# A top-k threshold search moved from VectorE counts to ScalarE sums of signs

## Chip, cores and metric

The kernel runs on one NeuronCore of a Trainium2 chip. The time is the device time of one execution in microseconds, the median of several runs. Engines: PE is TensorE (PEld its weight loads), DVE is VectorE, ACT is ScalarE, POOL is GpSimd, SP is the queue that issues most transfers.

## What is computed

For 32 images of 32 channels and 110 x 110 pixels: a group norm, a 7x7 convolution with dilation 5 to one channel, batch norm and `sigmoid(gelu(y))` as the importance of each pixel; the 192 most important pixels of each image become tokens, go through one attention and feed-forward block, and are written back; the normalised input is the residual. The search for the 192nd largest importance is the part that changes:

```python
imp = jax.nn.sigmoid(jax.nn.gelu(y, approximate=False))
xs = x * imp
flat = imp[:, 0].reshape(B, -1)
_, idx = jax.lax.top_k(flat, K)
idx = jnp.sort(idx, axis=1)
...
tokens = jnp.take_along_axis(xf, idx[:, :, None], axis=1)
...
xf = xf.at[jnp.arange(B)[:, None], idx].set(t2)
```

## The kernel before

Four images make a group (128 partitions: 4 images x 32 channels), and there are eight groups. The whole kernel is one hand-written order: a list of slots, `SLOTS`, from -11 to 368, with 30 slots (`U`) from one group to the next. In each slot every engine runs through its own list of `for g, n in at(s, START, N)` lines; `at` gives the group and step that are due in slot s. The engines work their lists strictly in the order written and meet at semaphores. Several groups are in the works at once: while group g is transposed and convolved, the importance of group g-1 is searched, and groups g-2 and g-3 are in attention and in the way back.

The stages that stand beside the search in a slot:

- `unit_in` (PE line 517, ACT copy `xt` line 812): transposes of the input into a table in memory.
- `conv_part` (PE line 533): the convolution as matmuls of fp32 weights `w_conv`, stored with 128 columns of which 77 are used, against 330 or 220 columns of `X`; `round_copy` on ACT takes 77 rows out of `cv`.
- `unit_back` (PE line 567 into bank `tr`, DVE line 1289 `res`, POOL line 1001 `finish`) and `spread` (PE line 580 `ib`, ACT line 834 `wgt`): the way back.
- attention: `scores` (PE line 651), `least_of` (DVE line 1244, the minimum), `exps` (ACT line 860), `turn` (PE line 664, ACT copy `pt` line 871), `values` (PE line 681, ACT copy `o_t`) and `values_turn` (PE line 688), then `rden` and `o_tok` on DVE. `score_at` says which of the 32 score units fall into which of 30 slots: slots 0, 2, 4, 5, 7, 9, 12, 14, 16, 17, 19 and 21 have two, slots 1, 3, 6, 8, 13, 15, 18 and 20 one, the others none.
- `bn_stats` pieces and `moments` on DVE for the norm of the next images.

The search halves an interval. From slot 40 of a group on, each of 25 slots has one step k: `count` on DVE (line 1088) compares 128 x 379 importances with the threshold and sums the hits of each partition, `count` on PE (line 547) sums over the 32 partitions of an image with the 0/1 matrix `blk` (fp16) into a column of bank `tr`, and `refine` on DVE (lines 1094 and 1097) moves the threshold. `count` on DVE is first in DVE's list, needs nothing from another engine after k = 0, and `refine` stands behind `unit_back` and `least_of`. On PE, `count` stands behind the slot's second `scores` and waits for the count and, because of the shared bank, for the slot's `res` on DVE; behind it come a second convolution part, `values`, and the next slot. On ACT the order in a slot is `unit_in`, first `turn`, first `exps`, `wgt`, second `turn`, second `exps`, `values`, `round_copy`, and the rest. After the search come `find_first`, `find_masks`, `find_ranks`, `find_hot`, the `pick` on PE and `find_index`, one slot after another, and the gather of the tokens. SP's `flat_load` brings the importances of the next group into `flat` when all counts are done.

Of the kernel before, what the change touches and what calls it, by code (L numbers as in the profile page):

```python
# [5 lines left out]
def preact_conv_token_attention(  # L6
# [21 lines left out]
    CW, CBLK = 5 * (H + 15), 7 * (55 * (H + 15) + 5)  # L28
    BASE, TALL = (0, 8, 15, 23), (8, 7, 8, 7)
    EPS = 1e-5  # L30
    TOPK_STEPS = 25

# [8 lines left out]
    with ctx:  # L43
# [29 lines left out]
        ident = take(128, 128)  # L73
        ones = take(128, 128)
        tri = take(H, H)
        blk_f = take(128, 128)
        head_mask = take(128, NB * NH)
        iota_k = take(H, K)
        slot_col = take(HALF, 2)
# [2 lines left out]
        tab_base = take(HALF, 8)  # L82
        imp_base = take(HALF, 8)
        bones_f = take(128, 128)
        blk = sb("blk", [128, 128], fp16)
        bones = sb("bones", [128, 128], bf16)
        zrow = sb("zrow", [H, H])


        w_conv = sb("w_conv", [128, 8, 128])  # L90
        w_small = sb("w_small", [128, KS, KS])
        wq = sb("wq", [128, 128])
        wk = sb("wk", [128, 128])
# [23 lines left out]
        imp = sb("imp", [H, NB, H])  # L117
        flat = sb("flat", [128, FL])
        th = sb("th", [128, 4])
        cnt = sb("cnt", [128, 1], fp16)  # L120
        tsel = sb("tsel", [128, NB])
        junk = sb("junk", [128, 4 * H], bf16)
        tb = sb("tb", [H, NB])
        gt = sb("gt", [H, NB, H], bf16)
# [68 lines left out]
        imp_w = raised("imp_w", 1, 16)  # L193
        flat_in = raised("flat_in", 1, 16)
        imp_in = raised("imp_in", 1, 16)
        cnt_ok = raised("cnt_ok", TOPK_STEPS)
        cnt_sum = raised("cnt_sum", TOPK_STEPS)
        small_rd = raised("small_rd", TOPK_STEPS + 2)
# [64 lines left out]

        LOAD, INTO, MOMENTS, NORMAL = -21, -11, -5, (-3, -2, -1)
        TAPS, SUM, GELU, IMP_OUT, FLAT = (10, 17, 25, 31), (13, 20, 28, 33), 34, 36, 38
        SEARCH, IMP_IN, MASKS, RANKS, PICK, INDEX = 40, 58, 65, 66, 68, 69
        GATHER, REST, SPLIT, PARTS_OUT = 70, 74, (80, 84, 86), 90
        EMBED, SCORES = 84, 88
        MIX, SCATTER, BACK = SCORES + 27, SCORES + 34, SCORES + 40
        IMPB = (BACK - 3, BACK + 1, BACK + 9, BACK + 16)  # L270
# [227 lines left out]
        def _(pe):  # L498
# [21 lines left out]
            def conv_part(g, r, first, last_z):  # L520

                b, q, half = r // 4, r // 2 % 2, r % 2
                m = NB * g + b
                if first == 0:
                    if r:
                        pe.wait_ge(cv_cp, upto(cv_cp, g, r - 1))
                    elif g:
                        pe.wait_ge(cv_cp, upto(cv_cp, g - 1))
                for z in range(first, last_z):
                    blk_in = 2 * q + z  # L530
                    pe.wait_ge(xn_ok, upto(xn_ok, g, 3 * b + blk_in // 2))
                    at0 = BW * blk_in + CUT[0] * half
                    last = mm(cv[:, 0:CUT[half]], w_conv[:, 4 * q + z],  # L533
                              X[:, m % XI, at0:at0 + CUT[half]], start=z == 0, stop=z == 3)
                if last_z == 4:
                    last.then_inc(conv_ok, 1)
# [5 lines left out]
            def count(g, k):  # L542

                for value in backed[-1:]:
                    pe.wait_ge(res_ok, value)
                pe.wait_ge(cnt_ok, upto(cnt_ok, g, k))
                mm(tr[:, COUNT + k:COUNT + k + 1], blk[:], cnt[:], start=True, stop=True).then_inc(cnt_sum, 1)  # L547
                searched.append(upto(small_rd, g, k))

            def unit_back(g, u):  # L550
# [244 lines left out]
        def _(act):  # L795
# [8 lines left out]
            def unit_in(g, u):  # L804
# [6 lines left out]
                bank = tr if g == 0 and u % 2 else xb  # L811
                nc.scalar.copy(xt[0:H, n % 4, :], bank[0:H, :]).then_inc(xt_cp, 1)  # L812

            def round_copy(g, r):
                b, q, half = r // 4, r // 2 % 2, r % 2
                act.wait_ge(conv_ok, upto(conv_ok, g, r))
                if half == 0 and (g or b):
                    act.wait_ge(cv_w[q], upto(cv_w[q], 0, NB * g + b - 1))
                rows = cvr[:, q, :].rearrange("p (r j) -> p r j", j=H + 15)[:, 3 * half:5 if half else 3, 15:H + 15]
                nc.scalar.copy(rows, cv[0:KS * OUT_T, 0:CUT[half]].rearrange("p (r j) -> p r j", j=H)).then_inc(cv_cp, 1)  # L820
# [76 lines left out]
            for s in SLOTS:  # L897
# [16 lines left out]
                for g, n in at(s, SCORES, U):  # L914
                    for k in score_at.get(n, [])[1:2]:
                        exps(g, k)
                for g, n in at(s, SCORES, U):
                    if n in value_at and value_at[n][1] == 0:
                        values(g, value_at[n][0])
# [123 lines left out]
        def _(dve):  # L1043
# [36 lines left out]
                sync()  # L1080
                v.tensor_copy(mom[3 * C:4 * C, m, :], mom[0:C, m, :]).then_inc(var_ok, 1)

            def count(g, k):

                if k == 0:
                    dve.wait_ge(flat_in, upto(flat_in, g))
                    link(v.memset(th[:, 0:1], 0.4375 + 0.5))
                v.tensor_scalar(junk[:, 0:FL], flat[:], th[:, 0:1], None, ALU.is_ge, ALU.add, accum_out=cnt[:]).then_inc(cnt_ok, 1)  # L1088

            def refine(g, k):  # L1090

                dve.wait_ge(cnt_sum, upto(cnt_sum, g, k))
                step = 2.0 ** -(k + 1)
                v.tensor_scalar(th[:, 1:2], tr[:, COUNT + k:COUNT + k + 1], K - 0.5, step, ALU.is_ge, ALU.mult).then_inc(small_rd, 1)
                dve.wait_ge(small_rd, upto(small_rd, g, k))
                if k < TOPK_STEPS - 2:
                    link(v.scalar_tensor_tensor(th[:, 0:1], th[:, 1:2], -step / 2, th[:, 0:1], op0=ALU.add, op1=ALU.add))
                elif k == TOPK_STEPS - 2:
                    link(v.scalar_tensor_tensor(th[:, 2:3], th[:, 1:2], -step, th[:, 0:1], op0=ALU.add, op1=ALU.add))
                    link(v.tensor_scalar(th[:, 0:1], th[:, 2:3], step / 2, None, ALU.add))  # L1100
                else:
                    link(v.tensor_tensor(th[:, 3:4], th[:, 1:2], th[:, 2:3], ALU.add))

            def find_first(g):
                v.tensor_scalar(tsel[:], first_chunk, th[:, 3:4], None, ALU.mult).then_inc(tsel_ok, 1)

            def find_masks(g):

# [200 lines left out]
            for z in range(8):  # L1309
                for s in range(4):  # L1310
                    low = 4 * (z // 4 * 2 + z % 4) + s - OUT_T * (z // 4) - 3
                    t0, t1 = max(0, low), min(OUT_T - 1, low + KS - 1)
                    if t0 <= t1 and 4 * (z // 4 * 2 + z % 4) + s < 2 * OUT_T:
                        q = slice(C * s, C * s + C)
                        taps = w_conv[q, z, 0:KS * OUT_T].rearrange("p (k t) -> p k t", t=OUT_T)
                        post(v.tensor_copy(taps[:, :, t0:t1 + 1], w_small[q, :, t0 - low:t1 - low + 1]))
            post(v.tensor_copy(blk[:], blk_f))
            for b in range(NB):
                post(v.tensor_copy(cs[:, b, 110:112], row_cols))
            sync()  # L1320
# [1 line left out]
            for s in SLOTS:  # L1322
# [4 lines left out]
                if s == 29:  # L1327
# [1 line left out]
                    dve.wait_ge(dve_set, upto(dve_set, 0, 2))  # L1329
                    link(v.tensor_tensor(bn[:, 5:6], bn[:, 1:2], bn[:, 7:8], ALU.mult))  # L1330
                    link(v.tensor_scalar(bn[:, 6:7], bn[:, 6:7], bn[:, 5:6], bn[:, 2:3], ALU.mult, ALU.add))
                for g, n in at(s, SEARCH, TOPK_STEPS):
                    count(g, n)
                for g, n in at(s, BACK, U):
                    unit_back(g, n)
                for g, n in at(s, SCORES, U):
                    for k in score_at.get(n, [])[0:2]:
                        least_of(g, k)
                for g, n in at(s, SEARCH, TOPK_STEPS):
                    refine(g, n)  # L1340
                for g, b, n in images(s, INTO, 6):
                    if g or b:
                        for k in ((0, 1), (2,), (3,), (4,), (5,), (6, 7))[n]:
                            piece(NB * g + b, k)
# [102 lines left out]
```

## Time and profile before

| | |
|---|---|
| median of 3 runs | 1443.58 us (1440.74 to 1449.26) |
| the profiled execution | 1442.07 us, span 1440.2 us |
| granted TensorE clock, mean | 0.873 of 2.4 GHz |
| busy: PE, weight loads | 1053.0 us, 831.5 us |
| busy: DVE | 1019.4 us |
| busy: ACT | 677.0 us |
| busy: POOL | 704.5 us |
| count on DVE (line 1088) | 200 of 600 ns, 120.0 us |
| weight loads of the convolution (line 533) | 1024 of 209 ns, 197.2 us |

Times are busy times of one profiled execution; an instruction is "idle before, <- releaser" when its engine stood still ahead of it, with the instruction that ended that. Matmuls are pipelined, so a group of four is given from the start of the first to the end of the last. A line number is that of the kernel shown above.

### The profile page before, as it was taken

Reading aid. Unit: us, or ns where it says so; the run is one execution under the profiler, and the core shown is the slowest. Engines: PE = TensorE matmul, PEld = TensorE weight load, DVE = VectorE, ACT = ScalarE, POOL = GpSimd, SP = SyncE. Lnnn points to the kernel's source line nnn. Section 1 sums busy time; section 2 is a strip of 40 time slices with the busy share of each in tenths; the row PEclk is TensorE's granted clock in tenths of the full one; section 3 lists DMA queues with packets and bytes.
Section 4 is the critical chain, followed back from the end, with each engine's and each line's share of the span. In section 5 each row is a group of like instructions: output and inputs, shape, how many; then the busy total and the mean of one; then the engine's idle time right before and its main releaser. Section 6 shows DMA issues by size and latency. Waiting matters only on the chain. (4 is left out here: it accounts for less than half of the span.)

```text
span 1440.2 us, 25206 instructions
## 1 busy us (share of the span) xinstructions
PE 1053.0 (73%) x7976; PEld 831.5 (58%) x7976; DVE 1019.4 (71%) x2970; ACT 677.0 (47%) x1538; POOL 704.5 (49%) x957
## 2 busy tenths in 40 slices
PE   1386666687977798778877887789757776768646
PEld 1365444475756676667666775567546565556524
DVE  8344778877787788777878788788778776554533
ACT  1244232254535464556545563556345545656533
POOL 0122213642744276547554674457545655864253
PEclk8699887988999899889988999899978889989855
DMA  9497776754555679567965887566534535446649
GB/s 189 118 270 226 190 206 155 186 134 112 136 145 136 173 208 242 156 180 205 249 173 163 216 234 203 160 175 166 132 107 112 156 81 147 128 117 183 175 146 272
DMA packets 181239, 247.11 MB, mean 172 GB/s; under 512 B 70741, under 2 KB 77141, under 8 KB 181109
## 3 DMA queue, kind: packets, MB, share of 16 engines
q1 hardware_dynamic: 170613, 238.47, 61.0%
q10 hardware_dynamic: 2304, 4.65, 1.5%
q0 software_dynamic: 8192, 2.40, 1.2%
q8 instruction: 65, 1.06, 0.3%
q14 instruction: 65, 0.53, 0.1%
HBM read 123.62 MB, written 121.80 MB: 170 GB/s over the span
## 5 line engine op out<-in xcount | busy, mean ns | idle before, releaser
L860 ACT ACTIVATE pr<-sc,least 96x192 f32<-96x192 f32 x512 | 185.0, 412 | 343.2 <-DVE least L1244 342.5
L1001 POOL TENSOR_SCALAR res<-res,mom 128x440 f32<-128x440 f32 (+1 forms) x256 | 155.5, 609 | 365.1 <-DVE res L1289 359.7
L533 PE MATMUL cv<-X,w_conv 128*128 128x330 f32 (+1 forms) x1024 | 315.4, 434 | 8.8 <-ACT cvr L820 5.4
L651 PE MATMUL sc<-k_t,qm 128*96 128x192 f32 x1024 | 235.5, 357 | 25.9 <-DVE idx L1187 7.7
L533 PEld LDWEIGHTS cv<-X,w_conv 128*128 128x128 f32 x1024 | 197.2, 209 | 51.4 <-ACT cvr L820 19.4
L834 ACT ACTIVATE wgt<-ib,eps_col,mom 128x440 f32<-128x440 f32 (+1 forms) x256 | 175.0, 690 | 104.4 <-PE ib L580 94.3
L1244 DVE TENSOR_REDUCE least<-sc 96x2 f32<-96x384 f32 x256 | 140.1, 550 | 115.6 <-PE sc L651 115.0
L812 ACT COPY xt<-xb 110x512 f32<-110x512 f32 x225 | 132.1, 587 | 176.3 <-PE xb L517 133.5
L517 PE MATMUL xb<-cst,X 128*110 128x128 f32 x900 | 154.5, 299 | 64.1 <-ACT xt L812 43.4
L651 PEld LDWEIGHTS sc<-k_t,qm 128*96 128x96 f32 x1024 | 168.9, 181 | 44.3 <-issue 31.3
L664 PE MATMUL pp<-cst,pr 96*96 96x96 f32 x1024 | 137.9, 259 | 55.8 <-ACT pt L871 53.2
L1289 DVE SCALAR_TENSOR_TENSOR res<-tr,mom,wgt 128x440 f32<-128x440 f32 (+1 forms) x192 | 122.4, 643 | 76.3 <-PE tr L567 65.8
L664 PEld LDWEIGHTS pp<-cst,pr 96*96 96x96 f32 x1024 | 103.3, 132 | 93.8 <-ACT pt L871 67.1
L517 PEld LDWEIGHTS xb<-cst,X 128*110 128x110 f32 x900 | 105.9, 143 | 84.0 <-ACT xt L812 47.0
L1066 DVE BATCH_NORM_STATS2 stats<-X 128x6 f32<-128x458 f32 (+3 forms) x256 | 140.6, 580 | 7.8 <-DMA X<-in_x 3.5
L567 PE MATMUL tr<-cst,rt 110*128 110x110 f32 x720 | 115.1, 289 | 39.4 <-issue 21.4
L956 POOL TENSOR_SCALAR X<-X,mom 128x1100 f32<-128x1100 f32 x96 | 120.4, 1258 | 47.2 <-PE tr L517 35.6
L993 POOL TENSOR_SCALAR qm<-q_t,cst 128x192 f32<-128x192 f32 x256 | 111.1, 445 | 65.3 <-PE sc L651 48.9
L871 ACT COPY pt<-pp 96x384 f32<-96x384 f32 x256 | 122.4, 478 | 17.3 <-PE pp L664 15.6
L1088 DVE TENSOR_SCALAR_CACHE_REDUCE junk<-flat,th 128x379 bf16<-128x379 f32 x200 | 120.0, 600 | 2.2
L547 PE MATMUL tr<-cnt,blk 128*128 128x1 f16 x200 | 34.9, 174 | 116.7 <-DVE junk L1088 63.6
L567 PEld LDWEIGHTS tr<-cst,rt 110*128 110x128 f32 x720 | 86.4, 158 | 51.7 <-issue 40.2
(174 smaller groups left out, 1543.4 us busy)
## 6 DMA issues: line engine op xcount, KB each, us to landing
table<-xt SPq DMA_DIRECT2D x240, 224.0 KB
rt<-table SPq DMA_DIRECT2D x240, 224.0 KB, 4.2
out<-res SPq DMA_DIRECT2D x320, 137.5 KB
X<-in_x SPq DMA_DIRECT2D x58, 412.5 KB, 6.1
X<-in_x SPq DMA_DIRECT2D x58, 343.8 KB, 4.7
conv_rows<-cvr SPq DMA_DIRECT2D x64, 188.0 KB
y<-conv_rows SPq DMA_DIRECT2D x64, 165.4 KB
out<-res SPq DMA_DIRECT2D x64, 68.8 KB
```

Source lines behind the costliest of these rows:

```text
L517: last = nc.tensor.transpose(bank[0:H, 128 * r:128 * r + 128], X[:, (NB * g + b) % XI, H * k:H * k + H], ident)
L533: last = mm(cv[:, 0:CUT[half]], w_conv[:, 4 * q + z], X[:, m % XI, at0:at0 + CUT[half]], start=z == 0, stop=z == 3)
L567: last = nc.tensor.transpose(bank[:, H * r:H * r + H], rt[0:H, n % RT, 128 * r:128 * r + 128], ident[0:H, 0:H])
L651: last = mm(sc[0:HALF, k % 2, K * h:K * h + K], qm[:, 2 * pair + h, HALF * half:HALF * half + HALF], k_t[:], start=True, stop=True)
L664: last = nc.tensor.transpose(pp[0:HALF, HALF * h:HALF * h + HALF], pr[:, unit % 2, 4 * hg + h, HALF * kh:HALF * kh + HALF], ident[0:HALF, ...
L812: nc.scalar.copy(xt[0:H, n % 4, :], bank[0:H, :]).then_inc(xt_cp, 1)
L834: last = A(wgt[:, n % 2, at0:at0 + w], ib[:, at0:at0 + w], ACT.Identity, scale=mom[:, NB * g + b, 2:3], bias=eps_col[:, 1:2])
L860: last = A(pr[:, unit % 2, 2 * pair + h, :], sc[0:HALF, k % 2, K * h:K * h + K], ACT.Exp, scale=-1.0, bias=least[:, k % 2, h:h + 1])
L871: nc.scalar.copy(pt[:, unit % 2, kh, 4 * hg:4 * hg + 4, :], pp[0:HALF, 0:4 * HALF].rearrange("p (h q) -> p h q", q=HALF)).then_inc(pt_cp, 1)
L1001: last = gp.tensor_scalar(v, v, 1.0, mom[:, NB * g + b, 0:1], ALU.mult, ALU.add)
L1066: post(v.bn_stats(stats[0:p, n, :], X[0:p, m % XI, lo:hi]))
L1244: v.tensor_reduce(least[:, k % 2], sc[0:HALF, k % 2, 0:2 * K].rearrange("p (h q) -> p h q", q=K), AX, ALU.min).then_inc(least_ok, 1)
```

## The change

The search takes 26 steps in place of 25. In the first 24, ACT computes Sign(flat - th) over the same 128 x 379 values and sums it in its accumulator; the sum of signs over an image, compared with 2K - (number of values) - 0.5, tells whether the threshold goes up or down, and values that equal the threshold count as half. `refine` on DVE keeps the negative threshold, as ACT's bias. The last two steps are exact counts on DVE (`count` and `settle`), which settle what ties leave open. The sums of signs need fp32: `cnt` becomes fp32, and the sum on PE uses the fp32 constant `blk` in place of an fp16 copy, which goes. `w_conv` is stored with 77 columns, and the convolution's matmuls write 77 rows of `cv`. `find_masks`, `find_ranks` and `find_rest` are one slot later; `pick`, `find_index` and the gather stay where they were. ACT's `count` stands behind the slot's second `exps`.

```diff
-    TOPK_STEPS = 25
+    SIGN_STEPS, EXACT_STEPS = 24, 2
+    TOPK_STEPS = SIGN_STEPS + EXACT_STEPS
...
-        blk_f = take(128, 128)
+        blk = take(128, 128)
...
-        blk = sb("blk", [128, 128], fp16)
...
-        w_conv = sb("w_conv", [128, 8, 128])
+        w_conv = sb("w_conv", [128, 8, KS * OUT_T])
...
-        cnt = sb("cnt", [128, 1], fp16)
+        cnt = sb("cnt", [128, 1])
+        act_junk = sb("act_junk", [128, FL], bf16)
...
-        SEARCH, IMP_IN, MASKS, RANKS, PICK, INDEX = 40, 58, 65, 66, 68, 69
-        GATHER, REST, SPLIT, PARTS_OUT = 70, 74, (80, 84, 86), 90
+        SEARCH, IMP_IN, MASKS, RANKS, PICK, INDEX = 40, 58, 66, 67, 68, 69
+        GATHER, REST, SPLIT, PARTS_OUT = 70, 75, (80, 84, 86), 90
...
-                    last = mm(cv[:, 0:CUT[half]], w_conv[:, 4 * q + z],
+                    last = mm(cv[0:KS * OUT_T, 0:CUT[half]], w_conv[:, 4 * q + z],
...
-                mm(tr[:, COUNT + k:COUNT + k + 1], blk[:], cnt[:], start=True, stop=True).then_inc(cnt_sum, 1)
+                mm(tr[:, COUNT + k:COUNT + k + 1], blk, cnt[:], start=True, stop=True).then_inc(cnt_sum, 1)
...
+            def count(g, k):
+                act.wait_ge(th_ok, upto(th_ok, g, k))
+                if k == 0:
+                    act.wait_ge(flat_in, upto(flat_in, g))
+                A(act_junk[:], flat[:], ACT.Sign, bias=th[:, 0:1], accum_out=cnt[:]).then_inc(cnt_ok, 1)
...
                 for g, n in at(s, SCORES, U):
                     for k in score_at.get(n, [])[1:2]:
                         exps(g, k)
+                for g, n in at(s, SEARCH, SIGN_STEPS):
+                    count(g, n)
...
             def refine(g, k):
                 dve.wait_ge(cnt_sum, upto(cnt_sum, g, k))
                 step = 2.0 ** -(k + 1)
+                v.tensor_scalar(th[:, 1:2], tr[:, COUNT + k:COUNT + k + 1], 2 * K - ALL - 0.5, -step, ALU.is_ge, ALU.mult
+                                ).then_inc(small_rd, 1)
+                dve.wait_ge(small_rd, upto(small_rd, g, k))
+                if k < SIGN_STEPS - 1:
+                    v.scalar_tensor_tensor(th[:, 0:1], th[:, 1:2], step / 2, th[:, 0:1], op0=ALU.add, op1=ALU.add).then_inc(th_ok, 1)
+                else:
+                    link(v.scalar_tensor_tensor(th[:, 2:3], th[:, 1:2], step, th[:, 0:1], op0=ALU.add, op1=ALU.add))
+                    link(v.tensor_scalar(th[:, 2:3], th[:, 2:3], -1.0, None, ALU.mult))
+                    v.tensor_scalar(th[:, 3:4], th[:, 2:3], step, None, ALU.add).then_inc(th_ok, 1)
...
+            def count(g, k):
+                dve.wait_ge(th_ok, upto(th_ok, g, k))
+                v.tensor_scalar(junk[:, 0:FL], flat[:], th[:, 3:4], None, ALU.is_ge, ALU.add, accum_out=cnt[:]).then_inc(cnt_ok, 1)
+
+            def settle(g, k):
...
-                for g, n in at(s, SEARCH, TOPK_STEPS):
-                    count(g, n)
+                for g, n in at(s, SEARCH):
+                    begin(g)
+                for g, n in at(s, SEARCH + SIGN_STEPS, EXACT_STEPS):
+                    count(g, SIGN_STEPS + n)
...
-                for g, n in at(s, SEARCH, TOPK_STEPS):
+                for g, n in at(s, SEARCH, SIGN_STEPS):
                     refine(g, n)
+                for g, n in at(s, SEARCH + SIGN_STEPS, EXACT_STEPS):
+                    settle(g, SIGN_STEPS + n)
```

## Rows read from the trace of the kernel before

**Rows 1.** The page, part 1: share of the span and instructions of each engine
```profile
PE 1053.0 (73%) x7976; PEld 831.5 (58%) x7976; DVE 1019.4 (71%) x2970; ACT 677.0 (47%) x1538; POOL 704.5 (49%) x957
```

**Rows 2.** Waits, whole span: who waited for whom, us in total, times, longest
```profile
ACT pr L860 <- DVE least L1244: 342.5, 193, 8.2
...
PEld tr L547 <- DVE junk L1088: 77.4, 47, 6.3
PEld tr L547 <- DVE res L1289: 67.6, 48, 3.4
```

**Rows 3.** Timeline, PE, double slot: start us, us, line, operation, tiles, count [idle before, releaser]
```profile
680.24 0.82 PE L651 MATMUL sc<-k_t,qm 128*96 128x192 f32 x4
680.89 0.17 PE L547 MATMUL tr<-cnt,blk 128*128 128x1 f16 x1
```

**Rows 4.** Timeline, DVE, the same stretch and the next slot's count
```profile
681.09 0.55 DVE L1244 TENSOR_REDUCE least<-sc 96x2 f32<-96x384 f32 x1 [1.36 <-PE sc L651]
...
682.97 0.60 DVE L1088 TENSOR_SCALAR_CACHE_REDUCE junk<-flat,th 128x379 bf16<-128x379 f32 x1
683.49 0.08 DVE L1088 DVE_READ_ACCUMULATOR junk<-flat,th 128x1 f16 x1
```

**Rows 5.** Timeline, ACT, the same stretch
```profile
681.68 0.73 ACT L860 ACTIVATE pr<-sc,least 96x192 f32<-96x192 f32 x2 [0.22 <-DVE least L1244]
```

**Rows 6.** Timeline, PE and ACT, a slot with one score unit
```profile
684.24 0.17 PE L547 MATMUL tr<-cnt,blk 128*128 128x1 f16 x1
...
685.28 0.71 ACT L834 ACTIVATE wgt<-ib,eps_col,mom 128x440 f32<-128x440 f32 x1
...
685.88 0.47 ACT L871 COPY pt<-pp 96x384 f32<-96x384 f32 x1
```

**Rows 7.** Lines by form, whole span: line, operation, shapes, count, busy us, mean ns
```profile
L547 PE MATMUL tr<-cnt,blk 128*128 128x1 f16 x200 | 34.9, 174 | 116.7 <-DVE junk L1088 63.6 <-DVE res L1289 52.7
...
L547 PEld LDWEIGHTS tr<-cnt,blk 128*128 128x128 f16 x200 | 20.1, 100 | 152.7 <-DVE junk L1088 77.4 <-DVE res L1289 67.6 <-issue 6.8
...
L826 ACT ACT_TABLE_LOAD x8 | 10.3, 1283 | 0.1
...
L892 ACT ACTIVATE hid<-sc,b_col 128x384 f32<-128x384 f32 x8 | 4.7, 587 | 0.3 <-PE sc L723 0.3
...
L587 PEld LDWEIGHTS tr<-tsel,cst 128*110 128x110 f32 x16 | 2.5, 193 | 0.4 <-DVE tsel L1105 0.3
...
L587 PE MATMUL tr<-tsel,cst 128*110 128x4 f32 x16 | 2.4, 219 | 0.0
```

**Rows 8.** Timeline, PE and ACT, slots without scores, and a late one (653)
```profile
653.00 0.18 PE L547 MATMUL tr<-cnt,blk 128*128 128x1 f16 x1 [2.39 <-DVE res L1289]
...
702.04 0.85 PEld L533 LDWEIGHTS cv<-X,w_conv 128*128 128x128 f32 x4 [0.20 <-ACT cvr L820]
702.04 1.38 PE L533 MATMUL cv<-X,w_conv 128*128 128x330 f32 x4
...
703.55 0.18 PE L547 MATMUL tr<-cnt,blk 128*128 128x1 f16 x1
703.64 0.72 ACT L834 ACTIVATE wgt<-ib,eps_col,mom 128x440 f32<-128x440 f32 x1 [1.17 <-PE ib L580]
```

**Rows 9.** Waits of DVE, 480 to 780 us
```profile
DVE res L1289 <- PE tr L567: 9.9, 10, 2.1
```

**Rows 10.** Waits, 181 to 296 us
```profile
PEld tr L547 <- DVE junk L1088: 37.6, 24, 5.7
```

**Rows 11.** Windows: busy us of each engine (instructions), PEclk, DMA share, GB/s
```profile
642.00:690.00 48.00, 42.27 (x390) 36.10 (x381) 37.28 (x123) 29.43 (x76) 33.06 (x45) 0.96 0.85 223
...
1020.00:1080.00 60.00, 37.89 (x229) 29.68 (x229) 44.08 (x120) 24.49 (x57) 25.14 (x38) 0.78 0.43 117
```

More of the change, by code:

```diff
@@ L195, in preact_conv_token_attention @@
         imp_in = raised("imp_in", 1, 16)
+        th_ok = raised("th_ok", TOPK_STEPS)
         cnt_ok = raised("cnt_ok", TOPK_STEPS)
@@ L1081, in moments, with begin @@
                 v.tensor_copy(mom[3 * C:4 * C, m, :], mom[0:C, m, :]).then_inc(var_ok, 1)
[L1083 to L1088, printed above, removed]
+            LOW, ALL = 0.4375, FCH * FL
+            def begin(g):
+                if g:
+                    dve.wait_ge(cnt_sum, upto(cnt_sum, g - 1))
+                v.memset(th[:, 0:1], -(LOW + 0.5)).then_inc(th_ok, 1)
             def refine(g, k):
@@ L1093, in refine @@
                 step = 2.0 ** -(k + 1)
+                v.tensor_scalar(th[:, 1:2], tr[:, COUNT + k:COUNT + k + 1], 2 * K - ALL - 0.5, -step, ALU.is_ge, ALU.mult
[11 more added lines that the diff above has]
+            def settle(g, k):
+                dve.wait_ge(cnt_sum, upto(cnt_sum, g, k))
+                step = 2.0 ** -k
                 v.tensor_scalar(th[:, 1:2], tr[:, COUNT + k:COUNT + k + 1], K - 0.5, step, ALU.is_ge, ALU.mult).then_inc(small_rd, 1)
                 dve.wait_ge(small_rd, upto(small_rd, g, k))
[L1096 to L1102, printed above, removed]
+                link(v.tensor_tensor(th[:, 2:3], th[:, 1:2], th[:, 2:3], ALU.add))
+                if k < TOPK_STEPS - 1:
+                    v.tensor_scalar(th[:, 3:4], th[:, 2:3], step / 2, None, ALU.add).then_inc(th_ok, 1)
             def find_first(g):
-                v.tensor_scalar(tsel[:], first_chunk, th[:, 3:4], None, ALU.mult).then_inc(tsel_ok, 1)
+                v.tensor_scalar(tsel[:], first_chunk, th[:, 2:3], None, ALU.mult).then_inc(tsel_ok, 1)
             def find_masks(g):
@@ L1314, in _ @@
                         q = slice(C * s, C * s + C)
-                        taps = w_conv[q, z, 0:KS * OUT_T].rearrange("p (k t) -> p k t", t=OUT_T)
+                        taps = w_conv[q, z].rearrange("p (k t) -> p k t", t=OUT_T)
                         post(v.tensor_copy(taps[:, :, t0:t1 + 1], w_small[q, :, t0 - low:t1 - low + 1]))
-            post(v.tensor_copy(blk[:], blk_f))
             for b in range(NB):
```

## The prediction

> **What bounds the kernel now.** I read the shares of the engines first [rows 1]: TensorE (PE) and VectorE (DVE) are both near 72% busy, ScalarE (ACT) at 47%. No engine is full over the span, so I read next who waits for whom [rows 2]. ACT's longest wait is for the minima of the scores on DVE (342.5 us in 193 waits): ACT stands behind DVE, not behind its own work. PE's weight loads for the search sum (line 547) wait 77.4 us for the count on DVE and 67.6 us for DVE's back-pass of the same slot, since that sum shares the bank `tr` with it. So in the middle of the kernel DVE hands out the pace, and a slot is a braid PE - DVE - ACT - PE. The third look is therefore one slot in order of time, on each of the three engines, to see what stands directly ahead of the search sum [rows 3 to 6]. A slot with two score units: PE begins the second unit's scores at 680.24 and the search sum at 680.89, with nothing between them [rows 3]; DVE begins that unit's minimum at 681.09 [rows 4]; ACT begins its exponentials at 681.68 and ends them at 682.41 [rows 5]. So today the sum is issued 1.5 us before ACT is through with the exponentials of the slot, and PE goes on.
>
> **Part 1: the count moves from DVE to ACT, behind the exponentials.** In the changed ACT loop `count` stands behind the second exponentials of the slot, and PE's sum stays where it was. ACT and PE work their queues in order. So the sum of step k now waits for a Sign which waits for the last exponentials (or `wgt`, or the copy of the turned attention, whichever is last) of the same slot. What queues behind the waiting sum on PE: the attention values, the next slot's transposes, back-pass, scores and convolution. Behind DVE's wait (`refine`): bn_stats pieces, `rden`/`o_tok`, moments, norms. ACT itself has just been served. All three engines thus meet at one point in each of the 24 sign slots; before, only PE and DVE met, and earlier.
>
> Price of a Sign on 128x379 with a column as bias: the nearest row is the Relu on 128x384 with a column bias, 587 ns [rows 7]. ACT instructions of a row overlap by about 0.1 us (685.28 + 0.71 is 0.11 beyond 685.88 [rows 6]). The read of an accumulator on ACT is not in the trace; DVE's takes 0.08 us [rows 4]; I let it cost 0 to 0.25 us. With the step to PE I take 0.75 us from the end of ACT's previous work to the start of the sum; bounds 0.55 and 1.0.
>
> The delay of a step is then (ACT's end of the slot's work) + 0.75 - (start of the sum today):
> - two score units: 682.41 + 0.75 - 680.89 = 2.27 us [rows 3, 5];
> - one score unit: behind the exponentials come `wgt` and the copy of the turned attention, which ends at 685.88 + 0.47 = 686.35; + 0.75 - 684.24 = 2.86 us [rows 6];
> - none: `wgt` ends at 703.64 + 0.72 = 704.36; + 0.75 - 703.55 = 1.56 us [rows 8]. Where DVE is late with its moments there is no delay: PE idled 2.39 us ahead of the sum at 653.00 for the back-pass alone [rows 8], and late slots without scores come out at zero in the same way.
>
> How many of each, from `score_at` and the slot numbers: steps k = 0 to 9 of group g stand on score slots 12 to 21 of group g-2 (six double, four single), k = 10 to 17 on slots without scores, k = 18 to 23 on score slots 0 to 5 of group g-1 (four double, two single). Groups 2 to 7 have the first kind, 1 to 7 the last: 64 double and 38 single steps; 40 steps without scores have a `wgt` ahead (groups 3 to 7). I take 2.27 us for a double step; for a single one the middle between that and 2.86, 2.55, since not each has a copy behind its `wgt`; for one without scores 0.8, the middle of 0 and 1.56: 64 x 2.27 + 38 x 2.55 + 40 x 0.8 = 145 + 97 + 32 = +274 us. In groups 0 and 1 up to k = 17 nothing stands ahead on ACT but a copy: no delay.
>
> **What DVE gets back.** A count occupies DVE for 0.52 us (682.97 to 683.49 [rows 4]), 200 of them become 16. It counts only where DVE is late. Between 480 and 780 us (62 slots) the back-pass on DVE waited for PE 10 times [rows 9], so DVE was late in five slots of six: 142 x 0.52 x 5/6 = -62 us. In the first two groups PE waits for DVE's count itself (37.6 us in 24 waits [rows 10]); 42 steps x 0.52 = -22 us. Slots in which DVE is already late by moments or norms hide part of a double slot's delay, because least and exponentials there wait for the second scores anyway: I allow 3 us in each of six groups, -18 us. Together -102 us; bounds -40 (an engine that waits at a meeting point gains nothing from a shorter queue) and -140.
>
> **Part 2: the rest.** The sum's weights turn from fp16 to fp32: 100 + 174 ns become, by the nearest fp32 row of this size, 193 + 219 ns [rows 7]; the added 0.14 us is in the 0.75. The two exact counts stay on DVE, one step is added (0.52 us plus sum and refine, about 1.3 us a group), and masks and ranks go one slot later while the pick stays: find_hot now stands in the slot of the pick, which waits for it. I take +1 us a group for both, +8 us together (0 to 20). The flat map of group g+1 is loaded at slot 68 of group g's count, behind step 25 at slot 65: SP's queue is not held.
>
> The convolution's weights: four loads take 0.85 us, beside four matmuls that take 1.38 us [rows 8]: the load of one runs under the stream of the one before. I put 77 columns at 0, between 0 and -85 ns (51/128 of 0.85/4 us) for each of 1024 loads, -87 us. Here the Trainium skill speaks otherwise ("TensorE: Matmul & The Clock Gate", LDWEIGHTS): load time goes with the columns, not the rows. By its figure 51 columns are worth 42 ns each, an estimate of -44 us if every load were bare; the rows show them covered.
>
> **Clock.** PE granted 0.96 where it was busy 42.27 of 48 us, and 0.78 where it was busy 37.9 of 60 us [rows 11]. With a stall of 2.3 us in most slots PE's share falls towards the second. PE's own stretch of a slot (transposes to scores, some 2 us) grows by a tenth in about 100 slots: +15 us, between 0 and +70.
>
> **Sum.** 274 - 102 + 8 + 15 = +195 us on the profiled run's 1442.1 (span 1440.2), 1637; that run is 1.5 us under the median of the three, 1443.6, from which it is 1639. I say 1640.
>
> **The rivals.**
> (a) DVE's relief wins. DVE is the engine that ends most waits, and ACT idles half of the span. If the Sign ran in one of ACT's gaps, 184 counts x 0.52 = -96 us would be left: 1350 us, faster. It decides on whether PE has over 2.3 us of other work between the second scores and the sum, or ACT a gap ahead of the exponentials in its order; [rows 3] show 0.65 us, which is the scores themselves. Chance 6%.
> (b) The delay is half hidden: the meeting point empties ACT's and DVE's queues, and the next slot starts without their backlog, and some loads get barer with the weaker overlap. Delay 274 x 0.7 = 192, relief 140 to 90, rest 8: +60 to +110, 1505 to 1555. Chance 12%, and 3% beside it for no change, where each of its parts is at its end.
> (c) The clock falls further: with PE idle for 40% of a slot its stretches run at 1.2 GHz more often, +70 rather than +15, and the Sign at its upper price (142 x 0.25 = +36): 1700 to 1780. Chance 15%.
> (d) Sign is not in the table that holds Exp, and every switch loads one: 1283 ns each [rows 7], two per step, 2 x 192 x 1.28 = +492 us, most of it in the chain: about 2100 us. Today a load returns to Exp once for each of the 8 Gelus [rows 7]; the copies, Identity and Relu between the exponentials load none. The Trainium skill ("ScalarE: Activation LUTs", Table sets) says that cheap functions such as relu and abs lie in every set, and that a switch costs some 2.7 us with its drain, by which it would be about 1000 us; whether Sign is one of them no run here shows. Chance 3%.
>
> **Numbers.** My forecast, 1560 to 1700 with 1640 the likeliest: 61%. Slower by over 0.5% (about what a measurement of this kernel can tell from no change) are it, (b), (c) and (d): 91%. Same 3%, faster 6%. The range of 8 in 10 leaves out (a), (d), no change and the upper end of (c): 1520 to 1760. The low end is near the bounds taken together: 274 - 142 x 0.2 (a Sign at 0.55) - 140 - 40 for half of what bare weight loads would give = +65, 1509. The high one: 274 + 36 - 40 + 20 + 70 = +360, 1804; I stop at 1760, since all of these at once are unlikely.
>
> **What would show it.** In the changed trace: PE's search sum waits for ACT, in place of DVE's count, 150 us or more in all; in a double slot scores, minimum, exponentials, Sign, sum in this order with PE idle over 2 us between scores and sum; DVE's wait for the sum over 200 us; DVE's share down by some 90 us of work and more by the longer span; COUNT to COUNT in double slots 6 to 7 us in place of 4 to 5.5. The loads of the convolution shorter, its matmuls' pace the same. Wrong would be: PE idle ahead of the sum under 1 us in score slots (then (a) or (b)), ACT_TABLE_LOADs beyond the two of each Gelu (d), conv matmuls closer together (weights).

## The result, and the profile after

The changed kernel takes 1754.4 us (median of ten runs, 1739.1 to 1762.6) against 1444.7 us for the kernel before in the same runs (1439.1 to 1450.9): a ratio of 1.213, 95% interval 1.2085 to 1.2177. The forecast was 1640 with a range of 1520 to 1760. So the sign and the range held, the range by 6 us, but of the 310 us that came the sum had found 195.

The page, part 1, of the changed kernel (busy us, share of the span, instructions):

```profile
span 1753.4 us, 25630 instructions
PE 1197.5 (68%) x8192; PEld 915.3 (52%) x8192; DVE 909.8 (52%) x2633; ACT 807.4 (46%) x1922; POOL 702.5 (40%) x957
```

Against [rows 1] DVE has lost 110 us of work (1019.4 to 909.8) and ACT has got 130 us more. PE has got 144 us more of busy time: the search sums went from 34.9 us [rows 7] to 85.3, and PE's busy time without them, for the same number of other matmuls (7,776), from 1018.1 to 1112.2 us. No engine is fuller than 68%: the time went into waiting, and into the same work done more slowly.

Who waited for whom over the whole span, as in [rows 2] (us in total, times, longest):

```profile
DVE th L1106 <- PE tr L549: 374.7, 176, 8.4
ACT pr L869 <- DVE least L1271: 363.3, 209, 5.8
PE tr L549 <- ACT act_junk L821: 289.6, 172, 6.5
...
PEld sc L607 <- DVE hot L1179: 39.9, 8, 5.6
```

PE's sum (now line 549) waits for the Sign on ACT (`act_junk`, line 821) for 289.6 us, DVE waits for PE's sum for 374.7 us, and ACT waits for DVE's minima as before, 363.3 us. PE's wait and DVE's come in 172 and 176 of the 192 sign steps, ACT's in the slots with scores: there the three waits form a ring, each engine standing behind the next.

A slot with one score unit in order of time, from the changed kernel's timeline, to be held against [rows 6] (start us, us, engine, line, operation, tiles, count, [idle before, releaser]):

```profile
783.95 0.72 ACT L869 ACTIVATE pr<-sc,least 96x192 f32<-96x192 f32 x2 [1.56 <-DVE least L1271]
784.57 0.71 ACT L843 ACTIVATE wgt<-ib,eps_col,mom 128x440 f32<-128x440 f32 x1
785.17 0.47 ACT L880 COPY pt<-pp 96x384 f32<-96x384 f32 x1
785.53 0.63 ACT L821 ACTIVATE act_junk<-flat,th 128x379 bf16<-128x379 f32 x1
786.04 0.20 ACT L821 ACTIVATION_READ_ACCUMULATOR act_junk<-flat,th 128x1 f32 x1
786.39 0.35 PE L549 MATMUL tr<-cnt,cst 128*128 128x1 f32 x2 [2.01 <-ACT act_junk L821]
786.67 1.33 PE L683 MATMUL ms<-pt,vpad 96*32 96x96 f32 x32
```

A slot with two score units, from the same timeline, to be held against [rows 3 to 5]:

```profile
792.18 0.82 PE L653 MATMUL sc<-k_t,qm 128*96 128x192 f32 x4
793.03 0.55 DVE L1271 TENSOR_REDUCE least<-sc 96x2 f32<-96x384 f32 x1 [1.36 <-PE sc L653]
793.62 0.72 ACT L869 ACTIVATE pr<-sc,least 96x192 f32<-96x192 f32 x2 [0.22 <-DVE least L1271]
794.24 0.60 ACT L821 ACTIVATE act_junk<-flat,th 128x379 bf16<-128x379 f32 x1
794.75 0.19 ACT L821 ACTIVATION_READ_ACCUMULATOR act_junk<-flat,th 128x1 f32 x1
795.08 0.35 PE L549 MATMUL tr<-cnt,cst 128*128 128x1 f32 x2 [2.08 <-ACT act_junk L821]
795.30 0.40 PE L690 MATMUL ms<-cst,o_t 128*96 128x128 f32 x2
795.47 0.16 DVE L1106 TENSOR_SCALAR th<-tr 128x1 f32<-128x1 f32 x1 [1.88 <-PE tr L549]
```

The reader is to see the order scores, minimum, exponentials, Sign, sum, with PE idle for 2.08 us between scores and sum. In [rows 3] the same sum began while the scores were still on PE.

The time by kind of step, worked out from the start of every search sum in both traces (a step lasts from the sum before it to its own, and that of k = 0 is in the row of the groups' gaps; "idle" is PE's idle time directly ahead of the sum):

| steps k = 0 to 23, by slot | before, us (idle) | after, us (idle) | difference |
|---|---|---|---|
| 64 with two score units | 289 (1) | 453 (143) | +164 |
| 38 with one | 160 (32) | 239 (82) | +79 |
| 40 without, `wgt` ahead on ACT | 153 (22) | 199 (50) | +46 |
| 50 others (groups 0, 1, early 2) | 144 (42) | 133 (23) | -11 |
| from step 23 to the next group's step 0, 7 times | 289 | 320 | +31 |
| behind the last step 23 | 259 | 263 | +4 |

The differences add up to 313 us, the difference of the two spans (1753.4 and 1440.2). Of the +289 in the first three rows, 220 is PE's idle time and 69 is something else.

### The profile page after: what moved, and what is told of

Same layout as the page of the kernel before. It is cut to its first block and busy times, and to the rows that moved or that the text cites. A ratio compares the mean times of both kernels' runs of the same rounds, so it can differ in the third digit from the quotient of the medians.

```text
span 1753.4 us, 25630 instructions
## 1 busy us (share of the span) xinstructions
PE 1197.5 (68%) x8192; PEld 915.3 (52%) x8192; DVE 909.8 (52%) x2633; ACT 807.4 (46%) x1922; POOL 702.5 (40%) x957
## 5 line engine op out<-in xcount | busy, mean ns | idle before, releaser
L869 ACT ACTIVATE pr<-sc,least 96x192 f32<-96x192 f32 x512 | 185.3, 412 | 364.0 <-DVE least L1271 363.3
L535 PE MATMUL cv<-X,w_conv 128*77 128x330 f32 (+1 forms) x1024 | 332.0, 453 | 5.9 <-POOL X L967 4.7
L549 PE MATMUL tr<-cnt,cst 128*128 128x1 f32 x416 | 85.3, 274 | 309.8 <-ACT act_junk L821 289.6
L549 PEld LDWEIGHTS tr<-cnt,cst 128*128 128x128 f32 x416 | 73.9, 221 | 379.9 <-issue 255.3
L653 PE MATMUL sc<-k_t,qm 128*96 128x192 f32 x1024 | 262.6, 388 | 13.5 <-issue 4.3
L1106 DVE TENSOR_SCALAR th<-tr 128x1 f32<-128x1 f32 x192 | 30.2, 158 | 375.2 <-PE tr L549 374.7
L535 PEld LDWEIGHTS cv<-X,w_conv 128*77 128x77 f32 x1024 | 168.1, 173 | 75.4 <-issue 24.7
L653 PEld LDWEIGHTS sc<-k_t,qm 128*96 128x96 f32 x1024 | 187.3, 200 | 33.5 <-issue 14.7
L666 PE MATMUL pp<-cst,pr 96*96 96x96 f32 x1024 | 156.9, 285 | 34.9 <-ACT pt L880 33.2
L519 PEld LDWEIGHTS xb<-cst,X 128*110 128x110 f32 x900 | 122.7, 161 | 84.4 <-ACT xt L814 48.6
L666 PEld LDWEIGHTS pp<-cst,pr 96*96 96x96 f32 x1024 | 125.3, 151 | 69.0 <-ACT pt L880 38.0
```

What stands on the lines that cost most here:

```text
L519: last = nc.tensor.transpose(bank[0:H, 128 * r:128 * r + 128], X[:, (NB * g + b) % XI, H * k:H * k + H], ident)
L535: last = mm(cv[0:KS * OUT_T, 0:CUT[half]], w_conv[:, 4 * q + z], X[:, m % XI, at0:at0 + CUT[half]], start=z == 0, stop=z == 3)
L549: mm(tr[:, COUNT + k:COUNT + k + 1], blk, cnt[:], start=True, stop=True).then_inc(cnt_sum, 1)
L653: last = mm(sc[0:HALF, k % 2, K * h:K * h + K], qm[:, 2 * pair + h, HALF * half:HALF * half + HALF], k_t[:], start=True, stop=True)
L666: last = nc.tensor.transpose(pp[0:HALF, HALF * h:HALF * h + HALF], pr[:, unit % 2, 4 * hg + h, HALF * kh:HALF * kh + HALF], ident[0:HALF, ...
L869: last = A(pr[:, unit % 2, 2 * pair + h, :], sc[0:HALF, k % 2, K * h:K * h + K], ACT.Exp, scale=-1.0, bias=least[:, k % 2, h:h + 1])
```

## The experiments

Theory: the Sign stands at the wrong place of ACT's queue, and the meeting of the three engines costs the bulk. Rivals: the relief of DVE, the fp32 sum, the later masks, the clock and the convolution's weights each carry the rest. All kernels were compared with the kernel before, whose medians in these runs were 1439.1 to 1441.0 us. Beside the changed kernel it had read 1444.7, so a difference from 1754.4 holds to some 6 us only: where 338, 67, +19 and 43 us are given below (experiments 1, 4, 3 and 5), the ratios to the kernel before make it 331, 62, +25 and 37.

**1. The Sign at the head of ACT's list of the slot**, the changed kernel otherwise.

```diff
+                for g, n in at(s, SEARCH, SIGN_STEPS):
+                    count(g, n)
...
                     for k in score_at.get(n, [])[1:2]:
                         exps(g, k)
-                for g, n in at(s, SEARCH, SIGN_STEPS):
-                    count(g, n)
```

> The changed kernel with ScalarE's count moved from behind the slot's second exponentials to the head of ScalarE's list for the slot; nothing else. Theory (the time went into the order of ScalarE's queue: the sum waits for exponentials it does not need): the stall of PE ahead of the sum falls from about 310 us to under 120, and the time to 1400 to 1500 us (1754 less the 290 us that the overlapped slots lost, with some 30 us of the later masks and 40 us of the fp32 sum still in). Rival (ScalarE as a whole is too full, or Sign and fp32 sum cost what they cost wherever they stand): above 1650 us, ScalarE then shows no idle time ahead of its copies.

Measured 1416.1 us, ratio 0.9835 (0.9798 to 0.9872): 338 us off the changed kernel by the order of one instruction on its engine, with nothing else touched. From its timeline, a step whose slot has two score units:

```profile
658.88 0.64 ACT L821 ACTIVATE act_junk<-flat,th 128x379 bf16<-128x379 f32 x1
659.39 0.21 ACT L821 ACTIVATION_READ_ACCUMULATOR act_junk<-flat,th 128x1 f32 x1
...
661.33 0.81 PE L653 MATMUL sc<-k_t,qm 128*96 128x192 f32 x4
661.98 0.28 PE L549 MATMUL tr<-cnt,cst 128*128 128x1 f32 x2
662.12 0.40 PE L690 MATMUL ms<-cst,o_t 128*96 128x128 f32 x2
```

Its waits over the whole span:

```profile
ACT pr L869 <- DVE least L1271: 238.7, 177, 5.2
...
DVE th L1106 <- PE tr L549: 91.6, 89, 10.7
ACT act_junk L821 <- DVE th L1110: 57.3, 46, 12.2
...
PE tr L549 <- ACT act_junk L821: 12.0, 14, 5.6
```

The Sign is through 2.4 us before the sum, which again follows the scores without a gap; PE's wait for it falls from 289.6 to 12.0 us. ACT now waits 57.3 us for the threshold, while its wait for the minima shrank by 125 us.

**2. The kernel before, with the meeting point alone.** The count stays on DVE; the sum waits in addition for what ACT does in the slot (the copy `xt`, `wgt`, the copy of the turned attention, the exponentials), for k below 24.

```diff
+                s = U * g + SEARCH + k
+                if k < 24:
+                    for g2, n in at(s, INTO, U):
+                        pe.wait_ge(xt_cp, upto(xt_cp, g2, n))
+                    for g2, n in at(s, BACK - 1, U):
+                        pe.wait_ge(wgt_ok, upto(wgt_ok, g2, n))
+                    for g2, n in at(s, SCORES, U):
+                        for j in turn_at.get(n, [])[0:2][-1:]:
+                            pe.wait_ge(pt_cp, upto(pt_cp, g2, j))
+                        for j in score_at.get(n, [])[0:2][-1:]:
+                            pe.wait_ge(e_ok, upto(e_ok, g2, j))
```

> The kernel before, counts on VectorE and fp16 sum as they were, with one thing added: in steps 0 to 23 PE's sum also waits until ScalarE is through with the slot's copies, wgt and exponentials. Theory (the meeting point by itself is the larger part): the stall without Sign is the delay less 0.75 us, 274 - 142 x 0.75 = 168 us, and the lower clock behind it some 20 to 60: 1610 to 1680 us. Rival (Sign and the fp32 sum are the larger part): under 1530 us.

Measured 1643.4 us, ratio 1.1411 (1.1378 to 1.1444). The waits of PE's sum, by what ended them:

```profile
PE tr L558 <- ACT pr L871: 119.3, 67, 3.3
...
PE tr L558 <- ACT pt L882: 60.9, 32, 5.1
...
PE tr L558 <- ACT wgt L845: 37.8, 20, 4.0
```

So 204 us of the 310 come from the meeting alone: no Sign, no fp32, the masks where they were. In the table's terms the three kinds of steps last 406, 219 and 169 us.

**3. DVE loaded as before.** The changed kernel with a count on DVE in each sign step whose result nothing reads.

```diff
+        dead = sb("dead", [128, 1])
...
+                    dve.wait_ge(flat_in, upto(flat_in, g))
+                for g, n in at(s, SEARCH, SIGN_STEPS):
+                    v.tensor_scalar(junk[:, 0:FL], flat[:], eps_col[:, 1:2], None, ALU.is_ge, ALU.add, accum_out=dead[:])
```

> The changed kernel with a count on VectorE added back at the head of each of the 24 sign slots, its result unused (0.52 us of VectorE each, 192 of them). If the relief of VectorE came as the prediction put it (62 and 22 us), this takes it away again: 1816 to 1840 us. If an engine that waits at a meeting point gains nothing from a shorter queue: 1754 to 1775.

Measured 1773.3 us, ratio 1.2304 (1.2231 to 1.2376): +19 us. The page's part 1 has DVE's work back near [rows 1]:

```profile
PE 1209.1 (68%) x8192; PEld 924.8 (52%) x8192; DVE 1008.8 (57%) x3017; ACT 808.5 (46%) x1922; POOL 703.0 (40%) x957
```

Some 99 us of work on DVE are worth 19 us of time, 0.1 us a step, once DVE stands at a meeting point and waits there anyway.

**4. The sum's weights and count in fp16 again.**

```diff
-        cnt = sb("cnt", [128, 1])
+        cnt = sb("cnt", [128, 1], fp16)
+        blk = sb("blk", [128, 128], fp16)
...
-                mm(tr[:, COUNT + k:COUNT + k + 1], blk, cnt[:], start=True, stop=True).then_inc(cnt_sum, 1)
+                mm(tr[:, COUNT + k:COUNT + k + 1], blk[:], cnt[:], start=True, stop=True).then_inc(cnt_sum, 1)
...
```

> The changed kernel with the 0/1 matrix and the counts in fp16 again (sums of signs of 379 values are whole numbers that fp16 holds), nothing else. Theory that the fp32 sum lies on the path: it holds PE about 0.25 us until the next instruction starts, against about 0.05 us in fp16, in 192 steps: 30 to 45 us faster, 1710 to 1725. Rival (its load is hidden in the stall, as the prediction put it): no change, 1745 to 1760.

Measured 1687.0 us, ratio 1.17 (1.1649 to 1.1751): the fp32 sum costs 67 us in the changed kernel, more than either expectation had. Nor, against what the section on the change says, was fp32 needed: the sum of 379 signs is a whole number of at most 379, which fp16 holds exactly. The same edit on top of experiment 1, to see whether that price hangs on the stall:

> Sign at the head of ScalarE's list and the sum in fp16. If the fp32 sum lies on PE's path whatever precedes it, 192 x 0.2 = 38 us off 1416: 1370 to 1385. If it was the stall and the clock behind it that made it dear (67 us in the changed kernel), 10 us or less here: 1405 to 1416.

Measured 1408.4 us, ratio 0.9782 (0.9757 to 0.9808): 8 us below experiment 1. So the fp32 sum is dear in the changed kernel's order and cheap in that of experiment 1, where PE rarely stands idle for it.

**5. PE kept busy in the stall.** 24 small bf16 matmuls, whose result nothing reads, ahead of each sum of groups 1 to 7.

```diff
+                for value in searched[-1:]:
+                    pe.wait_ge(small_rd, value)
+                if k < SIGN_STEPS and g:
+                    for _ in range(FILL):
+                        mm(tr[:, 488:512], bones[:], bones[:, 0:24], start=True, stop=True)
```

> The changed kernel with 24 small bf16 matmuls (24 columns, result unused) on PE in the stall ahead of each sum of groups 1 to 7. Theory that PE's lower clock after each stall is a large part of what was mis-sized: the granted clock rises from 0.82 to over 0.88 and the time falls by 40 to 100 us, to 1655 to 1715. Rival (the stall itself is all, the clock little): the clock rises and the time stays within 20 us; if the small matmuls run past the end of the stall, up to 60 us slower.

Measured 1711.2 us, ratio 1.1874 (1.183 to 1.1918): 43 us less by adding 4,032 matmuls. From its timeline a slot with one score unit, like that at 783.95 above:

```profile
791.08 0.75 PE L553 MATMUL tr<-bones 128*128 128x24 bf16 x24
...
792.96 0.38 PE L555 MATMUL tr<-cnt,cst 128*128 128x1 f32 x2 [1.13 <-ACT act_junk L827]
793.27 0.87 PE L689 MATMUL ms<-pt,vpad 96*32 96x96 f32 x32
```

The 32 matmuls behind the sum take 0.87 us here and 1.33 us in that slot of the changed kernel. That is one pair of slots. Over the whole span the convolution's matmuls against 330 columns tell it, in the order experiment 7 (the kernel before with 77 columns), changed kernel, this one:

```profile
L533 PE MATMUL cv<-X,w_conv 128*77 128x330 f32 x512 | 180.4, 478 | 5.1 <-ACT cvr L820 3.0 <-POOL X L956 1.9
...
L535 PE MATMUL cv<-X,w_conv 128*77 128x330 f32 x512 | 195.9, 512 | 4.7 <-POOL X L967 4.7
...
L536 PE MATMUL cv<-X,w_conv 128*77 128x330 f32 x512 | 184.3, 486 | 4.9 <-POOL X L973 4.3 <-ACT cvr L835 0.6
```

The mean granted clock over the span is 0.847 against 0.821 in the changed kernel and 0.873 before: it rose, but less than the 0.88 that was expected.

**6. The kernel before with masks, ranks and `rest` one slot later.**

```diff
-        SEARCH, IMP_IN, MASKS, RANKS, PICK, INDEX = 40, 58, 65, 66, 68, 69
-        GATHER, REST, SPLIT, PARTS_OUT = 70, 74, (80, 84, 86), 90
+        SEARCH, IMP_IN, MASKS, RANKS, PICK, INDEX = 40, 58, 66, 67, 68, 69
+        GATHER, REST, SPLIT, PARTS_OUT = 70, 75, (80, 84, 86), 90
```

> The kernel before with masks, ranks and the rest one slot later, the pick where it was, and 25 steps as before. Theory (find_hot in the slot of the pick makes PE wait, which makes up the 31 us by which the gaps from step 23 of one group to step 0 of the next grew): 15 to 30 us slower, 1456 to 1471. As the prediction put it, up to 8 us, 1441 to 1449; the rest of the 31 us is then the added step.

Measured 1455.2 us, ratio 1.0108 (1.0083 to 1.0133): +16 us, 2 us a group, just under what the theory said. The gaps between the groups' searches, counted as in the table, are 301 us (289 before): of the 31 us that they grew by in the changed kernel the later masks alone make 12. In experiment 2, which has neither later masks nor an added step, they are 298 us. The wait of the pick on PE for `hot`, from this kernel's waits:

```profile
PEld sc L605 <- DVE hot L1152: 40.2, 8, 5.6
```
The same wait in the kernel before:

```profile
PEld sc L605 <- DVE hot L1152: 11.6, 8, 2.2
```

**7. The kernel before with 77 columns of convolution weights.**

```diff
-        w_conv = sb("w_conv", [128, 8, 128])
+        w_conv = sb("w_conv", [128, 8, KS * OUT_T])
...
-                    last = mm(cv[:, 0:CUT[half]], w_conv[:, 4 * q + z],
+                    last = mm(cv[0:KS * OUT_T, 0:CUT[half]], w_conv[:, 4 * q + z],
...
```

> The kernel before with convolution weights of 77 columns and nothing else. Theory (loads lie under the stream): loads fall from 209 ns to about 130 to 175, and the time stays within 5 us of 1441. Rival (loads are bare): 20 to 87 us faster.

Measured 1438.2 us, ratio 1.0002 (0.9986 to 1.0018). This kernel's loads, from the lines by form:

```profile
L533 PEld LDWEIGHTS cv<-X,w_conv 128*77 128x77 f32 x1024 | 154.5, 160 | 76.0 <-ACT cvr L820 18.6 <-issue 9.6 <-POOL X L956 3.0
```
The same loads in the kernel before:

```profile
L533 PEld LDWEIGHTS cv<-X,w_conv 128*128 128x128 f32 x1024 | 197.2, 209 | 51.4 <-ACT cvr L820 19.4 <-issue 7.8 <-POOL X L956 2.9
```

Each load is 49 ns shorter, 43 us over the span, and none of it reaches the time. Beside it stands the rule that load time goes with the columns (the Trainium skill, "TensorE: Matmul & The Clock Gate", LDWEIGHTS): the loads got shorter with them, by 49 ns where the prediction's estimate from that page was 42, and the time does not move. This was tried on the kernel before alone, not on the changed one with its stalls.

**8. A version that beats both.** Experiment 4's second kernel with 23 sign steps and two counts, 25 halvings as in the kernel before, so that masks, ranks and `rest` return to their slots.

```diff
-    SIGN_STEPS, EXACT_STEPS = 24, 2
+    SIGN_STEPS, EXACT_STEPS = 23, 2
...
-        SEARCH, IMP_IN, MASKS, RANKS, PICK, INDEX = 40, 58, 66, 67, 68, 69
-        GATHER, REST, SPLIT, PARTS_OUT = 70, 75, (80, 84, 86), 90
+        SEARCH, IMP_IN, MASKS, RANKS, PICK, INDEX = 40, 58, 65, 66, 68, 69
+        GATHER, REST, SPLIT, PARTS_OUT = 70, 74, (80, 84, 86), 90
```

> Sign at the head of ACT's slot list, fp16 sum, and 23 sign steps + 2 exact counts in place of 24 + 2: 25 halvings as in the kernel before, so that masks, ranks and rest go back to slots 65, 66 and 74. If the longer gaps between the groups' searches come from masks that stand in the slot ahead of a pick that waits for them, then PE's wait in the pick for `hot` on DVE falls from 35-40 us to about 8-12 us, the gaps from about 311 us to 290 or below, and the time by the 16 us that masks one slot later cost alone plus about 8 us for the 8 steps that are gone: 1380 to 1392 us against 1408. If the pick waits for something else, the steps alone go: 1398 to 1405 us, and the wait for `hot` stays.

Measured 1391.5 us, ratio 0.9666 (0.9642 to 0.9691): 17 us below experiment 4's second kernel. Its wait for `hot`:

```profile
PEld sc L608 <- DVE hot L1181: 11.9, 8, 2.4
```

The wait is back at 11.9 us and the gaps between the groups' searches at 291 us (311 in experiment 4's second kernel, 289 before). With experiments 2 and 6 this tells where the table's +31 came from: 12 from masks one slot nearer to a pick that waits for them, 9 from what the meeting alone leaves behind it, and the rest, some 10, is left for the added step, which was not tried by itself. It is the fastest kernel of the study, 3.3% under the kernel before.

## Why the prediction was right, and where its sum was not

**The mechanism held.** The sum of step k stood behind a Sign that stood behind the slot's exponentials, and all three engines met there once a step. Experiments 1 and 2 show it from both sides: without the place in ACT's queue the loss is gone, with the meeting alone 204 us of it are there.

**The range held in part by luck.** The sum had 195 of the 310 us. The delay was priced too high and DVE's relief too high as well, and these two errors worked against each other; the fp32 sum, the clock and the masks were priced too low. The bounds taken together had given 1804, and 1760 was a choice, 6 us above the measured time.

**The price of the Sign held.** 0.75 us from the end of ACT's work to the sum: in the double slot above the exponentials end at 794.34 and the sum begins at 795.08, 0.74 us. The Sign takes 0.60 to 0.63 us where the Relu of [rows 7] gave 0.587, and the read of the accumulator 0.19 to 0.20 us within the allowed 0 to 0.25. PE's idle time in a double slot is 143/64 = 2.23 us; 2.27 was forecast.

**The delay as a sum was counted without what was there already.** The three kinds of steps show 143 + 82 + 50 = 275 us of idle time ahead of the sum, where 274 was forecast as an addition. But 55 us of idle time stood ahead of these sums before (1 + 32 + 22), nearly all in the slots with one or no score unit, and was not taken off: the net is +220. The prediction's own rows had it: the sum at 653.00 with its 2.39 us of idle time [rows 8] is step 1 of group 4, a slot with one score unit, and was used there for the slots without scores. For the single slots 97 us was said and +50 came; for those without scores 32 and +28.

**DVE's relief was the largest miss.** -102 us was forecast: -62 on "DVE was late in five slots of six" [rows 9], -18 on slots in which DVE is late with moments or norms, -22 for the first groups. Experiment 3, which gives the counts back to DVE, puts what they are worth at 19 us, where 84 was said (-62 and -22); the -18 was not tried. [rows 9] describe a queue that is late in the kernel before; in the changed one DVE waits for PE's sum 374.7 us, so what it does less of in a slot lies beside that wait. The text had this as its bound of -40 and did not choose it, though its own first step said that the three engines would meet once a slot: a term valued from the old bottleneck was kept after the forecast had moved the bottleneck. Of the -22 for the first two groups, where nothing stands ahead on ACT, half came in the changed kernel (the table's -11), and 19 with the sum in fp16 (144 to 125 us).

**The fp32 sum was given no term of its own.** The text put its added 0.14 us into the 0.75, but the 0.75 ends where the sum begins, and some 0.2 us of what it adds come behind that. It stands in the path of every step and costs 67 us (experiment 4). Part is plain in the timeline: the next matmul on PE begins 0.28 us behind the start of the sum (786.39 to 786.67), and 0.10 us behind it in the kernel before, whose sum stands in [rows 6] at 684.24 and is followed in its timeline by

```profile
684.34 0.87 PE L681 MATMUL ms<-pt,vpad 96*32 96x96 f32 x32
```

Over the steps the medians are 0.24 us or more after and 0.03 to 0.10 us before: some 0.2 x 192 = 38 us. It shows in the table too: with the sum in fp16 the first three rows come to 840 us in place of 891, with 271 us of idle time in place of 275, so that 47 of the 69 us of "something else" go with the fp32 sum. Of the 29 us that the 38 leave, 4 to 6 are the shift between the runs, and some 11 are slower work on PE: its busy time without the sums is 1101 us in fp16 (1136.4 less 35.4) against 1112.2, at a clock of 0.828 against 0.821. The rest is open. That the same edit gives only 8 us in the order of experiment 1 has one visible part: there the next matmul begins 0.14 us behind the sum's start (661.98 to 662.12), in place of 0.22 to 0.28.

**The clock was under-sized.** +15 us was forecast, 0 to 70 the bounds; a tenth of 2 us in 100 slots would have been 20. Granted clock by stretch in the changed kernel (columns as in [rows 11]):

```profile
780.50:783.80 3.30, 3.25 (x23) 2.69 (x24) 2.79 (x8) 0.96 (x2) 0.69 (x3) 1.00 0.30 87
784.00:786.30 2.30, 0.38 (x5) 0.18 (x3) 0.00 (x0) 2.24 (x6) 1.83 (x3) 1.00 0.78 181
786.60:789.40 2.80, 2.80 (x42) 2.50 (x42) 0.86 (x3) 0.97 (x3) 0.00 (x0) 0.56 0.83 183
...
793.00:795.20 2.20, 0.12 (x2) 0.15 (x3) 0.55 (x1) 1.72 (x6) 0.93 (x2) 1.00 0.77 164
795.30:798.00 2.70, 2.70 (x24) 2.56 (x24) 2.42 (x8) 0.96 (x2) 0.34 (x1) 1.00 0.15 42
```

After a stretch in which PE was busy 0.38 of 2.30 us the granted clock is 0.56, near the lower of its two levels (1.2 of 2.4 GHz), and the work behind takes half as long again; after a like stretch in the next slot (0.12 of 2.20 us) it stays at 1.00. So not every stall is paid twice, but experiment 5 takes back 43 us by busy-work alone. That may be a floor, since its mean clock of 0.847 is still under the 0.873 of the kernel before; no run shows more. Rival (c), 1700 to 1780, had this mechanism and holds the measured time, with another companion: the Sign was not at its upper price.

**Masks, pick and the added step: +8 said, +35 came** (31 between the groups, 4 behind the last step). The step that failed is "+1 us a group for both": the text saw that find_hot now stands in the slot of the pick which waits for it, and priced this at almost nothing, where PE's wait for `hot` goes from 11.6 to 40.2 us in eight picks. Experiment 6 gives 2 us a group for the masks alone; experiment 8, which takes both the later masks and the added step back, closes the gaps (311 to 291 us). The meeting alone adds 9 us to the gaps (experiment 2); what the added step costs by itself was not tried.

**The convolution's weights: 0 was said, 0 came** (experiment 7, on the kernel before), which fits the reason given: the loads lie under the streams [rows 8].

**The rivals.** (a), that DVE's relief wins, at 1350 us "if the Sign ran in one of ACT's gaps": for the kernel as it was changed it fell. Experiments 1, 4 and 8 built the case that it names; there its sign was right and its size was not: -31 us for the order and fp16 (1408.4 against 1439.1), -50 with the 25 halvings (1391.5 against 1441.0), against the -96 that pricing each count at its full length gave. (b), that the delay is half hidden, at 1505 to 1555: its 192 us of delay is not far from the net 220, for a reason that it did not name, the idle time that was there before; its time missed by 200 us, since it too set a relief of 90 to 140 us against the delay, and no fp32 sum and no clock beside it. (d) fell: the changed kernel loads ACT's tables as often as before, 8 and 8 around the Gelus and one at the start:

```profile
L833 ACT ACT_TABLE_LOAD x8 | 10.3, 1283 | 0.1
L835 ACT ACT_TABLE_LOAD x8 | 10.3, 1283 | 0.1
L814 ACT ACT_TABLE_LOAD x1 | 1.3, 1283 | 16.8 <-DVE vpad L1330 16.8
```

**The sum made good.** From 1441 the meeting gives 1643 (experiment 2); the Sign ahead of the sum, less DVE's relief, with masks and the added step gives 1687 (experiment 4, the changed kernel with fp16), +44; the fp32 sum gives 1754, +67, of which some 5 us are the shift between the runs. The slower clock is spread over the first and the last of these and has no number of its own beyond the 43 us of experiment 5.

## What to carry to other kernels

What it brings to move work to a half idle engine was decided here by where the instruction stands in that engine's queue, not by the engine's share: find who consumes it, and put it ahead of what the consumer doesn't need; here one place in the order was worth 338 us. Once a forecast has put a meeting point into the loop, every gain on an engine that waits there has to be priced again (99 us of work on DVE were worth 19 us here), and every instruction in the meeting chain at its full length and at the clock that the stall leaves. A step moved one slot later can cost what its consumer then waits (28.6 us more of wait, 16 us of time in experiment 6); look at who reads it in the next slot.

## What was not expected of the hardware

- An ACT instruction with an accumulator output is two in the trace: the ACTIVATE of 0.60 to 0.63 us and an ACTIVATION_READ_ACCUMULATOR of 0.19 us (mean 193 ns over 192), more than twice DVE's read of 0.08 us [rows 4].
- An fp32 matmul of one column is two records, and in the changed kernel PE's next matmul begins 0.24 to 0.28 us behind its start (medians by kind of step), against 0.03 to 0.10 us for fp16 before. In experiment 1, where the sum directly follows the scores, it was 0.14 us in the slot shown.
- Adding 4,032 matmuls made the kernel 43 us faster (experiment 5): idle time of 2 us on PE ahead of a wait is charged a second time, in some slots, by the clock of what follows.
